# Reciprocal root of eight layer norms: one power operation on GpSimd in place of logarithm, exponential and Newton step

### What is the reference?

```python
# tokenizer
x = patches @ W_patch + b_patch + pos_embed
coords = x @ W_coord + b_coord
spinor = x @ W_spinor + b_spinor
K0 = jnp.sum(spinor * spinor, axis=-1)
x_enh = (coords @ W_embed + b_embed) * K0[..., None] + x
mu = jnp.mean(x_enh, axis=-1, keepdims=True)
var = jnp.mean(jnp.square(x_enh - mu), axis=-1, keepdims=True)
x_norm = (x_enh - mu) * jax.lax.rsqrt(var + EPS) * ln_gamma + ln_beta     # norm n = 0
h = x_norm @ W_out + b_out
# then
h = h + attention(layernorm(h))                                            # norm n = 1
h = h + experts(layernorm(h))                                              # norm n = 2, unchanged
```

### What does the change do?

For norms 0 and 1, ScalarE now computes `2 * v + eps` by an Identity activation and stores it; GpSimd raises it to the power -0.5 in one tensor_tensor instruction, whose exponent is one column broadcast along the row; VectorE multiplies the negated centred values by that result and by minus gamma (norm 0) or -1 (norm 1) in one instruction. The square on GpSimd, the exponential on ScalarE and the two Newton instructions on VectorE are gone from these eight sequences. The order of the wave is the same. Two small constants are prepared at the start.

```diff
@@ ScalarE
             def deviation(n, c):
                 act.wait_ge(var_mm[n], c + 1)
-                act.activation(logvar[:, c, :], bB[c][:, 0:CW], ACT.Ln, bias=c_(C_EPS, 1), scale=2.0).then_inc(logvar_ready[n], 1)
-                act.wait_ge(logvar_ready[n], c + 1)
-                act.activation(rstd[:, c, :], logvar[:, c, :], ACT.Exp, scale=-0.5).then_inc(rstd_ready[n], 1)
+                act.activation(logvar[:, c, :], bB[c][:, 0:CW], ACT.Identity, bias=c_(C_EPS, 1), scale=2.0).then_inc(vareps_ready[n], 1)
@@ VectorE
+            dve.tensor_scalar(gneg[:, :], w(V_GAMMA, 1), -1.0, None, ALU.mult).then_inc(gneg_ready, 1)
...
             def norm(n, c, out, gamma=None):
-                dve.wait_ge(rstd2_ready[n], c + 1)
-                dve.scalar_tensor_tensor(rstd2[:, c, :], bB[c][:, 0:CW], EPS / 2, rstd2[:, c, :], ALU.add, ALU.mult).then_inc(refine_step[n], 1)
-                dve.wait_ge(refine_step[n], 2 * c + 1)
-                dve.scalar_tensor_tensor(rstd[:, c, :], rstd2[:, c, :], -1.5, rstd[:, c, :], ALU.add, ALU.mult).then_inc(refine_step[n], 1)
-                dve.wait_ge(refine_step[n], 2 * c + 2)
-                if gamma is None:
-                    dve.tensor_tensor(out, bA[c][:, 0:CW], rstd[:, c, :], ALU.mult).then_inc(norm_ready[n], 1)
-                else:
-                    dve.scalar_tensor_tensor(out, bA[c][:, 0:CW], gamma, rstd[:, c, :], ALU.mult, ALU.mult).then_inc(norm_ready[n], 1)
+                dve.wait_ge(rstd_ready[n], c + 1)
+                if gamma is not None:
+                    dve.wait_ge(gneg_ready, 1)
+                dve.scalar_tensor_tensor(out, bA[c][:, 0:CW], -1.0 if gamma is None else gamma, rstd[:, c, :], ALU.mult, ALU.mult).then_inc(norm_ready[n], 1)
@@ GpSimd
-            def square(n, c):
-                pool.wait_ge(rstd_ready[n], c + 1)
-                pool.tensor_tensor(rstd2[:, c, :], rstd[:, c, :], rstd[:, c, :], ALU.mult).then_inc(rstd2_ready[n], 1)
-            stages = (None, None, None, None, lambda c: square(0, c), None, None, None, lambda c: square(1, c), None, None)
+            pool.memset(mhalf[:, :], -0.5).then_inc(mhalf_ready, 1)
+
+            def deviation(n, c):
+                pool.wait_ge(mhalf_ready, 1)
+                pool.wait_ge(vareps_ready[n], c + 1)
+                pool.tensor_tensor(rstd[:, c, :], logvar[:, c, :], mhalf[:, :].to_broadcast([P, CW]), ALU.pow).then_inc(rstd_ready[n], 1)
+
+            stages = (None, None, None, None, lambda c: deviation(0, c), None, None, None, lambda c: deviation(1, c), None, None)
```

More of the change, by code:

```diff
@@ L102, in build @@
         qbias = sb("qbias", [P, 1])
+        gneg = sb("gneg", [P, 1])
+        mhalf = sb("mhalf", [P, 1])
         qT = xenh
@@ L167, in build @@
         bq1_ready, qbias_ready, band_ready = sem("bq1_ready"), sem("qbias_ready"), sem("band_ready")
+        mhalf_ready, gneg_ready = sem("mhalf_ready"), sem("gneg_ready")
+        vareps_ready = [sem(f"vareps_ready{n}") for n in range(2)]
         pads_ready, zeros_ready = sem("pads_ready"), sem("zeros_ready")
@@ L806, in take_k @@
                 dve.tensor_scalar(kT[:, c, :], bB[c][:, 0:CW], w(V_BK, 1), None, ALU.add).then_inc(k_ready, 1)
-            stages = (embed, None, enhance, None, None, lambda c: norm(0, c, ynorm[:, c, :], w(V_GAMMA, 1)), None, None, None,
+            stages = (embed, None, enhance, None, None, lambda c: norm(0, c, ynorm[:, c, :], gneg[:, :]), None, None, None,
                       lambda c: norm(1, c, xn[:, chunk[c]]), take_k)
```

### What did one profiled run look like?

One profiled execution on the slowest core, in us unless ns is written; L12 is line 12 of the kernel. 1 busy time (PEld: TensorE's weight loads), 2 busy tenths in 40 slices (PEclk: granted clock), 3 DMA queues, 4 the chain that ended last, 5 costly groups with the idle time before them and its releaser, 6 DMA issues.

```text
span 368.9 us, 7173 instructions
## 1 busy us (share of the span) xinstructions
PE 332.7 (90%) x1862; PEld 282.1 (76%) x1862; DVE 235.9 (64%) x472; ACT 208.8 (57%) x488; POOL 266.4 (72%) x296
## 2 busy tenths in 40 slices
PE   3999887677878966999999999999999999999994
PEld 2554345555665645999999999999999999999992
DVE  0123868657565489566776667766677666776665
ACT  1115774657656245466666666666666666666662
POOL 2000338887672245599999999999999999999992
PEclk9999999999996766899999999999999999999998
DMA  8920000010000001697746656466564665755202
GB/s 302 380 74 0 2 0 0 4 44 2 0 0 2 0 12 46 160 239 178 183 122 160 166 137 183 113 166 158 134 175 125 168 157 132 180 121 167 71 0 87
DMA packets 15580, 40.11 MB, mean 109 GB/s; under 512 B 2128, under 2 KB 11344, under 8 KB 15568
## 3 DMA queue, kind: packets, MB, share of 16 engines
q1 hardware_dynamic: 15568, 39.97, 40.8%
HBM read 38.76 MB, written 1.20 MB: 108 GB/s over the span
## 4 chain that ended last, share of the span: by engine, by line
POOL 33%; PE 23%; issue 18%; DVE 12%; ACT 9%; POOLq 2%; DMA 1%; ACTq 1%; DVEq 1%; SPq 0%
POOL hid L1043 23%; PE bank L343 5%; DVE prod L902 5%; POOL wl L1001 5%; ACT act_g L720 4%; PE bank L406 2%; PE bank L415 2%; POOL probs L983 2%; ACT wh L628 2%; DMA pat<-patches 1%; PE bank L437 1%; PE bank L460 1%; PE bank L366 1%; PE bank L372 1%; POOL khead L964 1%
## 5 line engine op out<-in xcount | busy, mean ns | idle before, releaser
L1043 POOL TENSOR_TENSOR hid<-prod,pat 128x392 f32<-128x392 f32 x128 | 146.2, 1162 | 14.0 <-DVE prod L902 13.8
L908 DVE TENSOR_TENSOR hidl<-hid,hidh 128x392 fp32r<-128x392 f32 x132 | 91.9, 696 | 63.2 <-ACT hidh L726 63.2
L726 ACT ACTIVATE hidh<-hid 128x392 fp32r<-128x392 f32 x132 | 69.4, 526 | 68.5 <-POOL hid L1043 68.2
L519 PE MATMUL bank<-x2h,wh 128*128 128x392 f32 x264 | 94.7, 359 | 0.5 <-ACT logits L704 0.5
L521 PE MATMUL bank<-x2h,wl 128*128 128x392 f32 x264 | 91.7, 347 | 0.0
L520 PE MATMUL bank<-x2l,wh 128*128 128x392 f32 x264 | 91.5, 347 | 0.0
L902 DVE TENSOR_TENSOR prod<-bank,act_g 128x392 f32<-128x392 f32 x132 | 73.5, 557 | 4.3 <-ACT act_g L720 4.3
L720 ACT ACTIVATE act_g<-bank 128x392 f32<-128x392 f32 x132 | 64.6, 490 | 15.9 <-PE bank L521 13.2
L519 PEld LDWEIGHTS bank<-x2h,wh 128*128 128x128 f32 x264 | 50.8, 193 | 5.0 <-ACT logits L704 0.7
L520 PEld LDWEIGHTS bank<-x2l,wh 128*128 128x128 f32 x264 | 51.1, 194 | 0.0
L521 PEld LDWEIGHTS bank<-x2h,wl 128*128 128x128 f32 x264 | 50.7, 192 | 0.0
(11 more groups left out here) (125 smaller groups left out, 415.6 us busy)
## 6 DMA issues: line engine op xcount, KB each, us to landing
pat<-gate_scratch SPq DMA_DIRECT2D x60, 392.0 KB, 5.2
wraw<-experts SPq DMA_DIRECT2D x33, 192.0 KB, 2.4
pat<-patches SPq DMA_DIRECT2D x3, 1176.0 KB, 12.4
pat<-gate_scratch SPq DMA_DIRECT2D x16, 98.0 KB, 2.8
pat<-patches SPq DMA_DIRECT2D x2, 588.0 KB, 4.8
out<-xman SPq DMA_DIRECT2D x4, 196.0 KB, 2.1
wts<-weights SPq DMA_DIRECT2D x1, 691.0 KB, 6.6
cst<-consts SPq DMA_DIRECT2D x1, 520.5 KB, 7.3
```

Of the source, the lines that this page charges most:

```text
L519: pe.matmul(b[:, 0:CW], wh[:, hs, a:a + P], x2h[:, c, :], start=True, stop=False)
L726: act.activation(hidh[:, c, :], hid[:, c % 2, :], ACT.Copy).then_inc(hidh_ready, 1)
L908: dve.tensor_tensor(hidl[:, c, :], hid[:, c % 2, :], hidh[:, c, :].bitcast(F32), ALU.subtract).then_inc(hidl_ready, 1)
L1043: pool.tensor_tensor(hid[:, c % 2, :], prod[:, c % 2, :], gate, ALU.mult).then_inc(hid_ready, 1)
```

### How long did it take before?

| what | value |
|---|---|
| median of 3 runs | 366.95 us (365.48 to 367.85) |
| the profiled execution's own time | 370.69 us |
| its span in the profile | 368.9 us |
| mean granted TensorE clock | 0.96 |
| busy TensorE / VectorE / ScalarE / GpSimd | 332.7 / 235.9 / 208.8 / 266.4 us |
| squares on GpSimd in the wave (L942) | 8, 840 ns median |

### Did it help?

New time over old: 2.317, so slower.

The changed kernel takes 851.53 us (median of 4 runs, 850.91 to 854.11) against 367.4 us for the one before (4 runs, 365.48 to 370.54): a ratio of 2.317, 95% interval 2.300 to 2.334. It is 484.1 us slower. The profile of the kernel before comes from a slow execution (370.69 us), whose excess lies behind the first fetch: from there to the end it took 313.45 us, against 308.8 us where the same code ran behind eight extra instructions on GpSimd.

What follows compares the result with a forecast made beforehand. The prediction took GpSimd as the bound: eight powers of an assumed 6 us from 36.7 us put the first fetch at 84.7 instead of 55.45 us, so 366.95 + 29 = 396 us, range 365 to 440 us.

Steps and rivals of the forecast that it cites:

- the price of the power: Duration X of one power on GpSimd, priced by no row; assumed seven times a 0.84 us multiplication, X = 6 us.
- upper end of 440 us: Top of the predicted range for the kernel's time; X = 12 us for a power on GpSimd would give 444 us.
- lower end of 365 us: Bottom of the predicted range for the kernel's time, 365 to 440 us around 396 us.
- the prediction's own other case: Power on GpSimd as cheap as the multiplication, X about 0.9 us: both norms shorten, kernel 362.5 us; faster by over 1%: 0.15.
- GpSimd as the bound: In the tokenizer's wave, eight powers run back to back on GpSimd, with the attention's first fetch behind them in its program.
- its sum: First power at about 36.7 us plus 8 x 6 gives the attention's first fetch at 84.7 us, 29 us later.
- The price at which this begins: Power duration X of about 2.5 us: below it the tokenizer's wave gets shorter, above it GpSimd becomes the bound.
- the assumed size: X = 6 us for each power on GpSimd, an estimate of seven times the multiplication of 392 columns.
- Attention and experts followed unchanged: Behind the first fetch nothing changes, so its whole delay of 29 us reaches the kernel's end.
- no engine full: Tokenizer's wave before the change is bound by latency, its chain of waits going engine to engine through one norm after another.
- two shortened sequences in series: Two norms lie in series for each chunk; each sequence loses 2.55 us and gains one power of X on GpSimd.
- 2 x (2.55 - 0.85) = 3.4 us: About the most to be won over two norms in series, plus under 2 us from emptier ScalarE and VectorE queues.

### Why was the prediction wrong?

The prediction said 396 us with a range of 365 to 440 us; the kernel takes 851.5 us. Its direction was right; the loss is 484 us and not 29 us, about 17 times as much.

- **The main cause of the outcome.** The power operation of GpSimd takes 62.84 us for 128x392 float32 values, and eight of them run back to back: 502.5 us on one engine, with the attention's first fetch behind them in the same program. The fetch starts at 538.53 us instead of 55.45 us, 483.1 us late, and the kernel ends 484.1 us later. With the powers turned into multiplications, and all else of the change kept, it took 362.1 us against 366.33 us; with the power in one norm of two it took 608.86 us, half of the loss.
- **The step that failed: the price of the power.** The prediction found no row that prices it and assumed seven times a multiplication, 6 us. It is 75 times the 0.84 us of a multiplication. Nothing in the profile of the kernel before bounded it from above. The assumption did not even follow from its own reasoning, which took a power for a logarithm, a product and an exponential, each a polynomial of many steps as dear as a multiplication, and then counted seven steps for all of it. No run shows of what steps a power is made; per column it takes 0.159 us, against at most 0.0021 us for a multiplication (0.84 / 392).
- **The range failed with it.** Its upper end of 440 us stood for a power of about 12 us, twice the assumption, which had no row behind it either. Its lower end of 365 us left out the prediction's own other case, a power as cheap as a multiplication with 362.5 us, though it gave a chance of 0.15 to a gain of over 1%.
- **GpSimd as the bound held.** The prediction said that, with a power of 6 us, GpSimd becomes the bound and its eight operations run without a gap, since TensorE has the next variance ready. The trace shows one stretch of 502.48 us for eight powers. With the measured price in its sum (start of the first power, plus eight powers, gives the first fetch), that is 36.7 + 8 x 62.84 = 539.4 us for the fetch against 538.53 us measured, the kernel comes to 366.95 + (539.4 - 55.45) = 850.9 us. The price at which this begins, given as about 2.5 us, was not tested: the sizes run are 0.84, 6.33 and 62.84 us.
- **The same sum near the assumed size.** With seven multiplications in place of each power, 6.33 us together, the sum gives 36.7 + 8 x 6.33 = 87.3 us for the first fetch and 398.8 us for the kernel; measured were 87.43 us and, in one run, 400.3 us. So the price was the one term of the sum that was wrong by more than 2 us.
- **Attention and experts followed unchanged.** That held as well. After the first fetch, the next 89.6 us hold 54.50 us of work on GpSimd against 55.48 us before, and TensorE's granted clock is 0.86 against 0.87.
- **What the change was worth without its price.** For a power as cheap as a multiplication the prediction gave 362.5 us; with multiplications 362.1 us were measured, and the fetch came 3.25 us earlier. The figure came out, but the picture behind it is not borne out: it had no engine full and two shortened sequences in series. From 36 us to the first fetch TensorE was busy for 17.10 of 19.45 us in the kernel before, and with multiplications for 15.84 of 16.20 us, its matmuls being the chain of waits from 39.18 to 49.99 us. No run separates what set the gain, so that it lies near the prediction's 2 x (2.55 - 0.85) = 3.4 us and a little more may be luck.

Where the power's time goes: it depends on the columns alone. Run by itself, it took 62.84 us for 392 columns, 31.61 us for 196 and 16.00 us for 98, that is 0.159 us per column, and 62.83 us for 1, 16 or 64 partitions. The GPSIMD Engine Reference of the Trainium skill, section Specifications, gives a core of GpSimd 16 float32 lanes for its 16 partitions; the equal times of 1 and 16 partitions agree with it in so far as leaving 15 of a core's partitions out saves nothing. The variance in this kernel is the same on all 128 partitions, so computing the root on one of them, which looks like a way out, would save nothing of the power's time. Fewer columns would: with the 392 variances of a chunk laid out as 98 partitions by 4 columns a power would take 0.4 + 4 x 0.159 = 1.0 us, an estimate from these figures, beyond the smallest size measured (98 columns) and without the cost of laying them out; no run tried it. What the 0.159 us per column are spent on inside the operation stays open; no run looked into it.

### What carries over to other kernels?

Look at what an instruction executes before you count instructions: one power on GpSimd replaced four cheap instructions on three engines and cost 62.84 us where they had cost 2.55 us together. An operation without a row of its own is a measurement to make first, alone, in a stretch of the old kernel where its engine has nothing to do (here GpSimd was idle for 34.65 us ahead of its first square, and a power of 98 columns takes 16.00 us); until then the range has to span the factors that its price may be off, multiplied by how many stand in series. Mechanism and price are separate questions: what a long operation on GpSimd holds up was readable from the trace, and at the true price the sum gives 850.9 us against 851.5 us measured.

### What did the runs show of the hardware that was not expected?

- A power on GpSimd (tensor_tensor, float32) costs 0.159 us per column and 0.4 us per instruction, independent of partitions from 1 to 128, of the form of the exponent (one broadcast column or a full tile) and of the values tried; a multiplication of 392 columns costs 0.84 us.
- TensorE's granted clock fell while it waited, at next to no cost. In the stretch of the powers the mean is 0.53, near the lower of the two levels (1.2 of 2.4 GHz); TensorE was busy there for 30.48 of 502.53 us, and 1.00 was granted in the same stage of the kernel before, where it was busy for 17.10 of 19.45 us. The two passes of a 128x392 matmul behind a power took 1.68 us; in the kernel before they took 0.93 us. The first row is of the changed kernel, the second of the kernel before:

```profile
99.64 1.68 PE L385 MATMUL bank<-x,wts 128*128 128x392 f32 x2 [59.36 <-DVE x L800]
```

```profile
41.09 0.93 PE L381 MATMUL bank<-x,wts 128*128 128x392 f32 x2 [0.16 <-DVE x L802]
```

The slower passes hide behind the next power. Behind the last one a little shows: on the chain of waits the first four passes of the attention's scores took 1.31 us instead of 0.67 us. In the 89.6 us from the first fetch on the clock is 0.86 against 0.87 before.
